# Second layer norm moved into the bodies of images 5 to 7, with its root on VectorE, and five MLP products moved into the drain

## The edit

Statistics of chunks 0 and 1 go to the body with `bs` = 5, their root to that with `bs` = 6, their subtraction, transposes and gain to that with `bs` = 7. Chunk 2 has statistics, root and subtraction at the end of the body with `bs` = 7. The root no longer takes ScalarE's Sqrt: VectorE makes a first value out of the variance's bits (shift, negate, add a constant) and refines it in three rounds of four operations; `own_root(c0, c1, part)` holds round `part`. The seven `keep_clock` products of the drain go, and the hidden products f = 0 to 4 come into it, with five PSUM banks for hidden products instead of four.

```diff
@@
+            def own_root(c0, c1, part):
+                ts = slice(c0 * CT, c1 * CT)
+                r, t, var = rstd[:, ts], newton[:, ts], mv[:, ts, 1]
+                if part == 0:
+                    dve.wait_ge(s_var, CHUNKS + c1)
+                    then(nc.vector.tensor_scalar(t, var, LN_EPS, None, ALU.add))
+                    then(nc.vector.tensor_scalar(shiftd[:, ts], t.bitcast(I32), 1, None, ALU.logical_shift_right))
+                    then(nc.vector.tensor_scalar(r.bitcast(I32), shiftd[:, ts], -1.0, float(SEED), ALU.mult, ALU.add))
+                else:
+                    then(nc.vector.tensor_tensor(t, r, r, ALU.mult))
+                    then(nc.vector.scalar_tensor_tensor(out=t, in0=var, scalar=LN_EPS, in1=t, op0=ALU.add, op1=ALU.mult))
+                    then(nc.vector.tensor_scalar(t, t, -0.5, 1.5, ALU.mult, ALU.add))
+                    then(nc.vector.tensor_tensor(r, r, t, ALU.mult))
@@ VectorE, body
                 biased(0)
                 biased(1)
                 divided(0)
-                if ln2:
-                    statistics(0, x_sb)
-                    statistics(1, x_sb)
+                if last:
+                    normed(0, x_sb, s_l2)
                 biased(2)
                 queries()
...
                 residual(0)
-                if ln2:
-                    statistics(2, x_sb)
+                if six:
+                    statistics(0, x_sb)
+                if seven:
+                    own_root(0, 2, 0)
+                    own_root(0, 2, 1)
+                if last:
+                    normed(1, x_sb, s_l2)
...
                 divided(1)
-                if ln2:
-                    inverse_roots(0, CHUNKS - 1, 3)
                 residual(1)
-                if ln2:
-                    normed(0, x_sb, s_l2)
-                    normed(1, x_sb, s_l2)
+                if six:
+                    statistics(1, x_sb)
+                if seven:
+                    own_root(0, 2, 2)
+                    own_root(0, 2, 3)
+                if last:
+                    statistics(2, x_sb)
+                    for part in range(4):
+                        own_root(2, 3, part)
                     normed(2, x_sb, s_l2)
@@ VectorE, after the bodies
-            inverse_roots(CHUNKS - 1, CHUNKS, 4)
+            for part in range(4):
+                own_root(CHUNKS - 1, CHUNKS, part)
@@ ScalarE, body
                 exp(bo, 4)
                 if is_turn(bo, B - 1):
-                    gained(0, s_l2t, V_LN2G, V_LN2B, s_l2e)
+                    gained(2, s_l2t, V_LN2G, V_LN2B, s_l2e)
                 exp(bo, 5)
-                if is_turn(bo, B - 1):
-                    for c in range(1, CHUNKS - 1):
-                        gained(c, s_l2t, V_LN2G, V_LN2B, s_l2e)
...
-                if is_turn(bs, B - 1):
-                    root(0, CHUNKS - 1, 2 * CHUNKS - 1)
...
                 exp(bs, 2)
+                if is_turn(bs, B - 1):
+                    gained(0, s_l2t, V_LN2G, V_LN2B, s_l2e)
                 exp(bs, 3)
+                if is_turn(bs, B - 1):
+                    gained(1, s_l2t, V_LN2G, V_LN2B, s_l2e)
@@ ScalarE, after the bodies
-            root(CHUNKS - 1, CHUNKS, 2 * CHUNKS)
...
@@ TensorE, body
                 sums(0)
-                if ln2:
-                    keep_clock(3)
                 attend(bo, 3, p)
+                turned(bo, 5)
                 if ln2:
-                    transposes(0, V_LN2G, s_l2t, s_l2e, s_l2)
-                turned(bo, 5)
+                    transposes(2, V_LN2G, s_l2t, s_l2e, s_l2)
+                    hidden(0)
+                    hidden(1)
                 project()
...
                 attend(bo, 4, p)
                 if ln2:
-                    for c in range(1, CHUNKS - 1):
-                        transposes(c, V_LN2G, s_l2t, s_l2e, s_l2)
+                    hidden(2)
                 turned(bs, 0)
                 output(0)
                 attend(bo, 5, p)
...
                 turned(bs, 1)
                 if ln2:
-                    keep_clock(1)
+                    hidden(3)
...
                 sums(1)
+                if is_turn(bs, B - 1):
+                    transposes(0, V_LN2G, s_l2t, s_l2e, s_l2)
                 attend(bs, 1, 1 - p)
                 turned(bs, 3)
...
                 if ln2:
-                    keep_clock(3)
+                    hidden(4)
+                if is_turn(bs, B - 1):
+                    transposes(1, V_LN2G, s_l2t, s_l2e, s_l2)
                 attend(bs, 2, 1 - p)
                 output(1)
@@ TensorE, after the bodies
-            pe.wait_ge(x2_done, 2 * B)
-            hidden(0)
-            for c in range(CHUNKS):
-                if c == 1:
-                    transposes(CHUNKS - 1, V_LN2G, s_l2t, s_l2e, s_l2)
-                if c + 1 < CHUNKS:
-                    hidden(c + 1)
-                output(c)
+            hidden(5)
+            mlp_output(0)
+            hidden(6)
+            hidden(7)
+            mlp_output(1)
+            pe.wait_ge(x2_done, 2 * B)
+            transposes(CHUNKS - 1, V_LN2G, s_l2t, s_l2e, s_l2)
+            hidden(8)
+            hidden(9)
+            mlp_output(2)
+            hidden(10)
+            hidden(11)
+            mlp_output(3)
```

More of the change, by code:

```diff
@@ L24 @@
 BF16 = mybir.dt.bfloat16
+I32 = mybir.dt.int32
 ALU = mybir.AluOpType
@@ L68 @@
 LEAST = -3e38
+SEED = 0x5F3759DF
 V_BU = 0
@@ L123, in build @@
         newton = sb("newton", [P, TILES])
+        shiftd = sb("shiftd", [P, TILES], I32)
         preload = sb("preload", [P, 1])
@@ L249, in build @@
         p_v = pair[:, 0:len(WINDOWS) * P].rearrange("p (j n) -> p j n", n=P)
-        hid_bank = bank[3:7]
-        out_bank = [bank[2], bank[7]]
+        hid_bank = [bank[3], bank[4], bank[7], bank[5], bank[6]]
+        out_bank = [bank[0], bank[2]]
         t_bank = bank[0:CHUNKS]
@@ L258, in build @@
         back_bank = [bank[i] for i in (2, 3, 6, 7)]
-        ln_bank = {V_LN1G: [bank[2], bank[1], bank[0], bank[0]], V_LN2G: [bank[0], bank[7], bank[0], bank[1]]}
+        ln_bank = {V_LN1G: [bank[2], bank[1], bank[0], bank[0]], V_LN2G: [bank[0], bank[0], bank[0], bank[1]]}
         xv = x.rearrange("(t p) c -> p t c", p=P)
@@ L435, in _ @@
             for c in range(CHUNKS):
-                pool.wait_ge(s_l2, max(c + 1, CHUNKS - 1))
+                pool.wait_ge(s_l2, c + 1)
                 t = slice(c * CT, (c + 1) * CT)
@@ L623, in _ @@
             images(body)
-            root(CHUNKS - 1, CHUNKS, 2 * CHUNKS)
-            for c in range(CHUNKS):
-                if c == 2:
+            for f in range(GROUPS * CHUNKS):
+                if f == 8:
                     gained(CHUNKS - 1, s_l2t, V_LN2G, V_LN2B, s_l2e)
[L628 to L632, removed]
+                c, m = f // GROUPS, f % GROUPS
+                act.wait_ge(s_h, f + 1)
+                act.activation(hid[:, m, c * CN:(c + 1) * CN], hid_bank[f % 5][:, :], ACT.Gelu,
+                               bias=vec[:, V_B1 + m:V_B1 + m + 1]).then_inc(s_he, 1)
         @block.tensor
@@ L638, in transposes @@
                 pe.wait_ge(src_ready, c + 1)
-                if c >= 2:
+                if ln == V_LN2G and c < CHUNKS - 1:
+                    wait(pe, evac, c)
+                elif c >= 2:
                     pe.wait_ge(evac, c - 1)
@@ L866, in _, with hidden, mlp_output @@
             pe.wait_ge(s_x1, CHUNKS)
+            def hidden(f):
+                c, m = f // GROUPS, f % GROUPS
+                if m == 0:
+                    pe.wait_ge(s_l2e, c + 1)
+                if f < 3:
+                    pe.wait_ge(max_done, UNITS * B - 2 + f)
+                elif f < 5:
+                    pe.wait_ge(p_done, UNITS * B - 4 + f)
+                else:
+                    pe.wait_ge(s_he, f - 4)
+                pe.matmul(hid_bank[f % 5][:, :], w1_sb[:, m * P:(m + 1) * P], xT[0:C, c * CN:(c + 1) * CN],
+                          start=True, stop=True).then_inc(s_h, 1)
+            def mlp_output(c):
+                pe.wait_ge(s_he, GROUPS * (c + 1))
+                if c == 0:
+                    pe.wait_ge(s_l2e, CHUNKS - 1)
+                elif c == 1:
+                    pe.wait_ge(weighted_done, 2 * B)
+                else:
+                    pe.wait_ge(s_oe, c - 1)
+                for j in range(CT):
+                    t = c * CT + j
+                    for m in range(GROUPS):
+                        mm = pe.matmul(out_bank[c % 2][:, j * C:(j + 1) * C], hid[:, m, t * P:(t + 1) * P], w2_sb[:, m, :],
+                                       start=(m == 0), stop=(m == GROUPS - 1))
+                mm.then_inc(s_o, 1)
             def body(bp, bs, bo, p):
@@ L963, in body @@
                 sums(0)
+                attend(bo, 3, p)
+                turned(bo, 5)
                 if ln2:
-                    keep_clock(3)
-                attend(bo, 3, p)
-                if ln2:
-                    transposes(0, V_LN2G, s_l2t, s_l2e, s_l2)
-                turned(bo, 5)
```

(5 more changed lines are left out.)

## The program it belongs to

```python
h = neighborhood_attention(layer_norm(x, ln1_g, ln1_b), w_qkv, b_qkv, rpb, w_proj, b_proj, nh, k)
x = x + h
y = layer_norm(x, ln2_g, ln2_b)          # mean and variance over the 96 channels, eps 1e-5
y = gelu(y @ w1 + b1) @ w2 + b2          # 96 -> 384 -> 96
return x + y
```

## Where the time went without the edit

| | before |
|---|---|
| time, median of 3 | 222.49 us |
| the profiled execution: time, span | 224.53 us, 222.7 us |
| granted TensorE clock, mean over the span | 0.981 |
| busy: PE, DVE, ACT, POOL | 193.3, 139.1, 102.1, 72.4 us |
| chain that ended last: PE, DVE, ACT | 69%, 17%, 5% |
| DVE idle before its score operations L1244 | 18.4 us in 192 |

### Profiler output for the unedited kernel

How to read it: one execution, slowest core, us unless ns; L and a number is a source line. 1 busy time by engine, 2 the same in 40 slices (tenths; PEclk the granted TensorE clock), 3 DMA queues, 4 the chain that set the end, 5 groups by cost and what they waited for, 6 DMA issues and landing times.

```text
span 222.7 us, 6384 instructions
## 1 busy us (share of the span) xinstructions
PE 193.3 (87%) x2560; PEld 153.0 (69%) x2560; DVE 139.1 (62%) x647; ACT 102.1 (46%) x192; POOL 72.4 (33%) x77
## 2 busy tenths in 40 slices
PE   0249999979997998998898998989898787999994
PEld 0249798969765845787686886878787564647773
DVE  1465816661549987579597777879596989361111
ACT  2334496616776024263354453434344345636530
POOL 6032085000000005176675354536455351501000
PEclk9999999996999999999999999999999969999998
DMA  6729500000000000000000000000000000000112
GB/s 166 171 39 318 217 0 1 0 3 0 0 3 0 0 3 0 4 3 0 3 3 4 4 0 6 1 3 4 3 3 4 3 0 4 0 0 3 35 35 71
DMA packets 7184, 6.24 MB, mean 28 GB/s; under 512 B 4642, under 2 KB 6915, under 8 KB 7027
## 3 DMA queue, kind: packets, MB, share of 16 engines
q1 hardware_dynamic: 5586, 4.57, 7.1%
q10 hardware_dynamic: 1344, 0.77, 1.4%
q0 software_dynamic: 224, 0.49, 0.7%
HBM read 5.05 MB, written 0.79 MB: 26 GB/s over the span
## 4 chain that ended last, share of the span: by engine, by line
PE 69%; DVE 17%; ACT 5%; DMA 3%; issue 3%; SPq 1%; DVEq 0%
PE bank L914 8%; PE bank L901 7%; PE bank L648 6%; DVE shown L1244 5%; PE pair L886 5%; PE bank L1011 5%; PE bank L1021 5%; PE bank L930 5%; DVE den L1265 4%; DMA x<-in_x 3%; PE bank L742 3%; PE pair L875 3%; PE pair L742 3%; PE bank L713 2%; PE bank L686 2%
## 5 line engine op out<-in xcount | busy, mean ns | idle before, releaser
L419 POOL TENSOR_TENSOR shown<-shown,nm 128x512 f32<-128x512 f32 x48 | 49.4, 1041 | 95.2 <-DVE nm L1244 94.6
L1244 DVE CUSTOM_DVE_ANT_0 shown<-bank,bias_sb 128x128 f32<-128x128 f32 x192 | 43.2, 285 | 18.4 <-PE bank L901 10.1
L567 ACT ACTIVATE prob<-bank 128x512 f32<-128x512 f32 x48 | 28.5, 596 | 40.9 <-PE bank L914 40.9
L914 PE MATMUL bank<-cst,shown 128*128 128x128 f32 x192 | 32.1, 291 | 0.0
L914 PEld LDWEIGHTS bank<-cst,shown 128*128 128x128 f32 x192 | 21.0, 144 | 4.2 <-issue 0.5
L930 PE MATMUL bank<-prob,vaug 128*32 128x32 f32 (+1 forms) x1152 | 21.6, 209 | 1.1 <-ACT prob L567 1.1
L930 PEld LDWEIGHTS bank<-prob,vaug 128*32 128x32 f32 x1152 | 15.0, 112 | 9.5 <-ACT prob L567 3.5
L901 PE MATMUL bank<-kc,qm 32*128 32x128 f32 x384 | 18.7, 283 | 2.1 <-DVE nm L1244 2.1
L901 PEld LDWEIGHTS bank<-kc,qm 32*128 32x128 f32 x384 | 15.6, 186 | 5.0 <-DVE nm L1244 2.2
L1265 DVE RECIPROCAL den<-pair 128x128 f32<-128x128 f32 x16 | 15.2, 953 | 1.4 <-PE pair L945 1.4
L1244 DVE DVE_READ_ACCUMULATOR2_ANT nm<- 128x1 f32 x192 | 15.6, 81 | 0.0
(11 more groups left out here) (141 smaller groups left out, 334.1 us busy)
## 6 DMA issues: line engine op xcount, KB each, us to landing
bias_sb<-in_bias SPq DMA_DIRECT2D x1, 1536.0 KB, 9.1
x<-in_x SPq DMA_DIRECT2D x4, 192.0 KB, 5.1
x_sb<-in_x SPq DMA_DIRECT2D x4, 192.0 KB, 4.5
out<-x SPq DMA_DIRECT2D x4, 192.0 KB, 2.1
vaug<-in_lw ACTq DMA_DIRECT2D x1, 384.0 KB, 5.8
w_sb<-in_w POOLq DMA_DIRECT2D x2, 144.0 KB, 6.0
vaug<-in_ow ACTq DMA_DIRECT2D x1, 192.0 KB, 7.0
ob_sb<-in_obs SPq DMA_DIRECT2D x1, 192.0 KB, 7.9
```

Of the source, the lines that this page charges most:

```text
L419: nc.gpsimd.tensor_tensor(shown[u % 3][:, :, :], shown[u % 3][:, :, :], nm[u % 3][:, :].unsqueeze(2).to_broadcast([P, HALF, P]), ALU.subtr ...
L567: act.activation(prob[u % 3][:, :, :, :].rearrange("p h i q -> p (h i q)"), p_t[u % 2][:, :], ACT.Exp).then_inc(p_done, 1)
L914: mm = pe.transpose(p_t[u % 2][:, h * P:(h + 1) * P], shown[u % 3][:, h, :], ident)
L1244: last = nc.vector.tensor_tensor_reduce(shown[u % 3][:, h, :], p_s[u % 3][:, h * P:(h + 1) * P], bias_sb[:, g, f * HALF + h, :], 1.0, LEAS ...
```

## Measured

Run time went up by 1.9%.

| | before | after |
|---|---|---|
| time, median | 223.0 us (4 runs) | 227.56 us (4 runs, 225.34 to 228.09) |
| ratio, 95% interval | | 1.0186 (1.0102 to 1.027) |
| the profiled execution: time, span | 224.53, 222.7 us | 227.35, 225.5 us |
| granted TensorE clock over the span | 0.981 | 0.955 |
| busy: PE, DVE, ACT, POOL | 193.3, 139.1, 102.1, 72.4 us | 193.5, 145.6, 97.8, 72.4 us |

A forecast was written before the change was run, and what follows sets the result against it. TensorE's nearly gapless queue was taken to set the end: 222.5 - 2.7 (drain and tail) - 2.0 (image 7's body) = 217.8 us with the clock held, plus 1.5 us for a halved clock: 219.3; predicted 219.2 us, range 216.8 to 221.2.

The forecast's parts named there:

- strongest way to no gain: Image 7's body and drain: clock halves behind both waits, stays low through all five MLP products (4.3 us); 222 us results.
- both waits: TensorE's waits for VectorE: 2.08 us in image 7's body before the change, 3.8 us forecast in the drain after it.
- the price of the halved clock: Drain: clock expected to halve behind TensorE's 3.8 us wait, as behind 2.08 us before, costing some 1.5 us.
- Drain and tail with the clock held: Last body's drain and the tail: walking TensorE's queue, with savings and new waits, gives 2.7 us less.
- The terms of the tail: Tail: five MLP products leave it at 0.87 us each; the last output exposes a Gelu, about 0.7 us.
- the prediction's walk through TensorE's queue: Drain and tail: products and two chunks' transposes (1.0 us) go, TensorE idles 3.8 us; 2.7 us less.
- VectorE's chain: Drain, ahead of chunk 2's transposes: statistics 1.1, fifteen root operations 3.0, subtraction 1.0; 5.1 us where 3.0 us stood.
- The body of image 7: Statistics and table loads go; a subtraction, transposes and 0.8 us of root delay come: 2.0 us less.
- The two table loads: Image 7's body: a load for Sqrt (1.28 us) and one back hold the next Exp; both go.
- the 0.8 us of the forecast: Image 7's body: root delay coming from the body before, 0.8 us, counted against the savings.
- The bodies of images 5 and 6: The rest of the moved work there falls mostly into VectorE's waits; no term in the sum.

## Afterwards

### Why the prediction was wrong

It forecast 219.2 us (its sum as written gives 219.3 us), faster by 1.5%; measured was 1.9% slower. Its strongest way to no gain, the clock at half behind both waits and through all five MLP products, priced at 222 us, is what happened, and it cost more than that. Below, the drain runs from image 6's last projection to image 7's, and the tail from there to the end.

**The main cause.** VectorE's layer norm of the third chunk (chunk 2) leaves TensorE 3.63 us without work in the last body. Its granted clock fell from 1.00 to 0.50 (2.4 to 1.2 GHz) inside that wait and stayed there for about 13.7 us, over the five MLP products, nearly to the end of the last, and image 7's remaining attention but its last projection. With four unread products put into the wait, and nothing else changed, the ratio to the kernel before went from 1.0186 to 0.9929: filling the wait brought back 2.6%, 5.7 us, more than the whole change gains without the loss. As the transposes behind the wait start no earlier with it (5.95 us for 5.96 us after image 6's last projection), this is the price of the halved clock. In the profiled executions 4.85 us of it lie in the drain (12.97 for 17.82 us).

**The failed step: the price of the halved clock.** The prediction saw the wait (3.8 us forecast, 3.63 us measured) and expected the clock to halve, but took 1.5 us for it, from the body of image 7 before the change, where the clock had been low for some 3 us behind a wait of 2.08 us (window of the kernel before, with its clock, 0.50, third from the end):

```profile
180.30:183.30 3.00, 3.00 (x37) 2.48 (x34) 1.99 (x18) 1.83 (x2) 1.77 (x2) 0.50 0.00 0
```

In the drain the low clock lasted about four times as long, and the stretch from the end of the wait to the last projection took 11.9 us where 7.0 us were enough with the clock held: 4.8 us for the 1.5 us of the sum. The length of one low stretch was carried over to another, with no row that bore on it.

In the profiled executions the span grew by 2.8 us where the sum had 3.2 us less. Of these 6.0 us the price of the clock in the drain is 3.3 us, image 7's body 1.5 us, drain and tail with the clock held 1.1 us, and the stretch ahead of image 7's body 0.1 us.

The Trainium skill, "TensorE: Matmul & The Clock Gate", in its part on the clock gate, says that "the default state is throttled, and activity releases the throttle". The trace agrees that the clock fell while TensorE idled, but 11.44 us of unbroken work stood between that wait and the release, so here activity alone did not release it soon; the measurement decides.

**Drain and tail with the clock held.** Forecast: 2.7 us less. Measured with the four unread products: the drain 1.93 us longer (12.97 for 11.04 us), the tail 3.55 us shorter (22.11 for 25.66 us), so 1.6 us less. The terms of the tail were right: with the five products moved back behind the drain the tail grew by 4.3 us, and the last output waited 0.78 us for its Gelu, forecast 0.7 us. So the drain was 1.1 us longer than the prediction's walk through TensorE's queue gave; at which of its steps was not settled. VectorE's chain was priced rightly in the drain: with two of three rounds of the root left out (eight operations) the drain shrank by 1.59 us, the full 0.20 us for each.

**The body of image 7.** Forecast: 2.0 us less. Measured: 0.53 us less in the changed kernel (14.07 for 14.60 us), and 1.25 us less where its clock held, in the profiled execution with four unread products in the drain (13.35 us). The two table loads and the two chunks of statistics did go. The root's last eight operations ahead of the first scores let TensorE wait 0.68 us for GpSimd's subtraction, near the 0.8 us of the forecast. What was missed shows behind it, in TensorE's and VectorE's timelines of the changed kernel: the clock fell behind a wait of 0.96 us, so that scores took 1.77 us for 1.17 us, and VectorE's second subtraction was slow:

```profile
175.92 0.66 PE L946 MATMUL bank<-cst,shown 128*128 128x128 f32 x4 [0.68 <-POOL shown L422]
...
178.87 1.77 PE L933 MATMUL bank<-kc,qm 32*128 32x128 f32 x24 [0.96 <-DVE nm L1279]
180.57 1.11 PE L946 MATMUL bank<-cst,shown 128*128 128x128 f32 x4
```

```profile
176.94 1.04 DVE L1247 TENSOR_SCALAR xn<-x_sb,mv,rstd 128x96 f32<-128x96 f32 x4
...
178.90 1.82 DVE L1247 TENSOR_SCALAR xn<-x_sb,mv,rstd 128x96 f32<-128x96 f32 x4
```

One chunk's subtraction took 1.04 us as forecast and the other 1.82 us, while GpSimd ran its own subtraction from 178.90 us on. With the clock held the second took 1.81 us too, and the profile's chain of what ended last goes through it there. Its extra 0.8 us are as much as is missing of the forecast then (2.0 less 1.25 us); no run took it away, so that is a reading and not shown.

**The bodies of images 5 and 6.** Forecast: most of what was put there falls into VectorE's waits, and the sum has nothing for it. The first took 12.11 us as before; the second 12.62 us (171.53 - 158.91) for 12.11 us. Seven root operations lie in it (1.4 us), and the wait for VectorE at its end grew from 0.61 to 1.01 us (the kernel before, then the changed one):

```profile
171.40 0.46 PE L952 MATMUL pair<-wproj_sb,att 128*128 128x96 f32 x2 [0.61 <-DVE att L1267]
171.53 0.46 PE L984 MATMUL pair<-wproj_sb,att 128*128 128x96 f32 x2 [1.01 <-DVE att L1302]
```

The changed kernel had come to this body 0.38 us sooner, so that only 0.13 us are left in the span.

**What the change is worth.** Five MLP products out of the tail save 4.3 us. The layer norm's new places and its root on VectorE, with unread products in the long wait and in the places of the five, and these five left in the tail, gave a ratio of 1.0125 (1.0058 to 1.0192), a loss of 2.8 us. It holds nine unread products in the drain, where the kernel before has seven. The two together are a gain of 1.5 us, 0.7%, as was measured with the clock held.

**What stays open.** Why the clock stayed low for 13.7 us behind the wait of 3.63 us and for some 3 us behind shorter ones was not tried. Nor was it settled why the clock of image 7's body holds in some executions of the same code and falls in others.

### What to carry to other kernels

A product that nobody reads can be the cheapest work of a drain: before one is replaced, look at which wait it filled, and keep a filler in every wait that the change makes or lengthens. A granted clock that falls is priced by the work that stands behind the wait, to the end of the low stretch, and not by the length of another low stretch in the same trace; where a wait nearly doubles, price the case that all of the work behind it runs at half clock. Small dependent operations on VectorE are cheap in busy time (0.17 us) but a chain of fifteen is 3 us when another engine waits for its end.

### What the runs showed of the hardware

- In the changed kernel the clock fell inside a wait of 3.63 us, about 1.6 us after TensorE's last work, and stayed at half through 11.44 us in which TensorE was busy without a gap. With two unread products in the same wait (1.92 us left empty) it did not fall in the profiled execution.
- In the body of image 7, where the changed kernel and the one with four unread products in the drain have the same code, the clock fell in the first behind 0.96 us of waiting and held in the second: scores of 1.77 us and of 1.17 us behind it.
- A VectorE subtraction from SBUF to SBUF (four instructions of 128 x 96) took 1.04 us alone and 1.82 us beside a GpSimd operation of 1.04 us; the run with four unread products shows it again with 1.81 us. The extra time lay in the first of the four, which began with GpSimd's: 1.10 us for 0.32 us.
